# Two of four batches first: the front of the other two is woven into attention

**Profile.** How to read it: one execution, slowest core, us unless ns; L and a number is a source line. 1 busy time by engine, 2 the same in 40 slices (tenths; PEclk the granted TensorE clock), 3 DMA queues, 4 the chain that set the end, 5 groups by cost and what they waited for, 6 DMA issues and landing times.

```text
span 570.6 us, 9594 instructions; the slowest of 8 cores (557.7 to 570.6 us)
## 1 busy us (share of the span) xinstructions
PE 510.5 (89%) x3590; PEld 337.8 (59%) x3590; DVE 344.2 (60%) x730; ACT 238.3 (42%) x647; POOL 266.1 (47%) x251
## 2 busy tenths in 40 slices
PE   4989898968999999569999999989999989999996
PEld 3865576746677776343555556645557545544585
DVE  1576766784445666854566666577664756677243
ACT  1623441244343655242455534445443545355300
POOL 8164321253923310205598875356564267677501
PEclk9999999975556999665799999999999989999999
DMA  7940000022112226200000000000000000000000
GB/s 206 283 120 0 2 1 1 2 64 66 32 38 61 66 65 198 90 1 0 2 1 1 2 1 1 2 7 2 1 1 0 2 9 0 1 2 1 2 1 16
DMA packets 13009, 19.24 MB, mean 34 GB/s; under 512 B 2367, under 2 KB 9232, under 8 KB 12834
## 3 DMA queue, kind: packets, MB, share of 16 engines
q1 hardware_dynamic: 12962, 18.62, 11.3%
HBM read 18.20 MB, written 0.41 MB: 33 GB/s over the span
## 4 chain that ended last, share of the span: by engine, by line
PE 66%; DVE 21%; ACT 6%; issue 4%; DMA 1%; POOL 1%; SPq 0%; POOLq 0%; DVEq 0%; ACTq 0%
PE psum L570 61%; DVE pmax L1353 9%; PE psum L653 3%; ACT probsT L916 1%; DMA a_bo<-in_L_attn_bo 1%; DVE drec L1368 1%; ACT hid L916 1%; PE psum L602 1%; DVE xf_tok L1127 1%; PE psum L743 1%; DVE attn L1127 1%; DVE kblock L1288 1%; DVE stat L1119 1%; ACT q_hl L916 1%; DVE q_hl L1345 1%
## 5 line engine op out<-in xcount | busy, mean ns | idle before, releaser
L916 ACT ACTIVATE prob_ring<-psum 120x400 f32<-120x400 f32 (+2 forms) x224 | 101.2, 468 | 124.8 <-PE psum L570 122.4
L1503 POOL TENSOR_TENSOR scores<-scores,prob_ring 120x800 f32<-120x800 f32 x63 | 118.3, 1877 | 33.3 <-ACT prob_ring L916 30.1
L1353 DVE TENSOR_REDUCE pmax<-psum 100x1 f32<-100x480 f32 (+1 forms) x192 | 113.4, 649 | 15.6 <-PE psum L570 15.1
L570 PE MATMUL psum<-prob_ring,ctx_tok 120*64 120x200 f32 (+1 forms) x768 | 91.0, 360 | 0.0
L570 PE MATMUL psum<-q_hl,hid 128*120 128x400 f16 (+1 forms) x192 | 73.4, 382 | 5.9 <-ACT prob_ring L916 4.7
L570 PEld LDWEIGHTS psum<-prob_ring,ctx_tok 120*64 120x64 f32 (+1 forms) x768 | 48.3, 141 | 29.8 <-issue 13.3
L1503 POOL TENSOR_TENSOR scores<-prob_ring 121x800 f32<-121x800 f32 x16 | 30.0, 1877 | 59.9 <-ACT prob_ring L916 59.9
L570 PEld LDWEIGHTS psum<-q_hl,hid 128*120 128x120 f16 (+1 forms) x192 | 26.2, 136 | 47.3 <-issue 29.5
L570 PE MATMUL psum<-prob_ring 64*96 64x64 f32 (+3 forms) x224 | 48.8, 351 | 4.6 <-ACT score_w L916 3.8
L570 PE MATMUL psum<-q_hm,kblock 65*121 65x400 f16 (+1 forms) x144 | 48.9, 339 | 0.0
L1426 POOL TENSOR_TENSOR kblock<-expq,rows_sb 128x400 f16<-128x400 f16 x32 | 26.5, 851 | 46.6 <-PE psum L570 36.7
(11 more groups left out here) (186 smaller groups left out, 930.9 us busy)
## 6 DMA issues: line engine op xcount, KB each, us to landing
prob_ring<-in_head_w SPq DMA_DIRECT2D x16, 288.0 KB, 2.8
f_W<-in_L_ffn_W SPq DMA_DIRECT2D x2, 1024.0 KB, 11.9
prob_ring<-in_head_w SPq DMA_DIRECT2D x16, 96.0 KB, 2.9
ctx_tok<-in_ctx SPq DMA_DIRECT2D x4, 360.0 KB
a_weights<-in_a_weights SPq DMA_DIRECT2D x1, 1024.0 KB
prob_ring<-in_head_w SPq DMA_DIRECT2D x16, 64.0 KB, 3.0
f_W<-in_L_ffn_w_gate SPq DMA_DIRECT2D x1, 1024.0 KB, 6.0
a_weights<-in_L_ffn_w_up SPq DMA_DIRECT2D x1, 1024.0 KB, 8.0
```

The costliest lines, as they stand in the source:

```text
L570: return nc.tensor.matmul(out, lhsT, rhs, start=start, stop=stop)
L916: return nc.scalar.activation(out, in_, func, **kw)
L1353: V.tensor_reduce(pmax[:, h, p:p + 1], w[0:T, 0:chunk_at((p + 1) * CPIECE) - chunk_at(p * CPIECE)], AX.X, ALU.max).then_inc(sem("work_free ...
L1503: G.tensor_tensor(psums[0:K, :, :], old[0:K, :, :], prob[g % 4][0:K, :, :], ALU.add)\
```

**Starting point.**

- three runs, median (lowest, highest): 604.76 us (569.81, 607.53)
- profiled execution, slowest core: 570.6 us
- other cores of the profiled execution: 557.7 to 567.8 us
- TensorE (PE) busy: 510.5 us, 89%
- weight load of TensorE (PEld): 337.8 us, 59%
- VectorE (DVE): 344.2 us, 60%
- ScalarE (ACT): 238.3 us, 42%
- GpSimd (POOL): 266.1 us, 47%

**Computes.**

```python
x = ln(x + linear_attention(x))                    # a0: elu features, cumulative sums   (ln1)
x = ln(x + causal_attention(x, ctx[:T], heads=16)) # x0: 4 rounds of 4 heads              (ln2)
x = ln(x + W2 @ gelu(0.1 * round(W1 @ x / 0.1)))   # f0                                   (ln3)
x = ln(x + bit_attention(rms(x), heads=32, kv=8))  # a1: quantised weights, 8 rounds of 4 (ln4)
x = ln(x + latent_attention(x, ctx, heads=16))     # softmax over all 1444 positions      (ln5)
x = ln(x + W_down @ (silu(W_gate @ x) * (W_up @ x)))                                    # (final)
```

**Change tried.** Slots 2 and 3 follow slots 0 and 1, one stage behind, only up to `q_x0`. All stages after it are run by slots 0 and 1 alone; those of slots 2 and 3 become items of `ITEMS`: 16 in the opening, then four for each pair of chunks until none is left. The working banks 6 and 7 come free only when the front of slots 2 and 3 has ended. The 48 steps of `prepare_head` are spread over the stages of slots 0 and 1 from the first round of `x0` on. The rounding of the bit weights is done at `xT1` instead of `hid_b`, and two steps that were tied to slot 3 are tied to slot 1.

```diff
-LAG = 1
-LONG_LAG = 3
...
-LATE = [stage for group in GROUPS[len(GROUPS) - LAG:] for stage in group]
+AHEAD = FRONT.index("q_x0") + 1
+LATE = [stage for stage in FRONT[AHEAD:] if "pause" not in str(stage)]
 def front_order():
     taken = 0
-    for g in range(len(GROUPS)):
-        for stage in GROUPS[g]:
-            for j in range(HALF):
-                yield stage, j
-        while taken < g + 1 - lag_of(g):
-            for stage in GROUPS[taken]:
-                for j in range(HALF, SLOTS):
-                    yield stage, j
+    for at, stage in enumerate(FRONT):
+        for j in range(HALF):
+            yield stage, j
+        while taken < min(at, AHEAD):
+            for j in range(HALF, SLOTS):
+                yield FRONT[taken], j
             taken += 1
...
-        ROUND_AT = "hid_b"
-        PREP_FROM = "ln3"
+        ROUND_AT = "xT1"
+        PREP_FROM = ("x0", 0, "scores")
         PREP_TO = "out_a1"
-        PREP_SLOTS = (1, 3)
+        PREP_SLOTS = (0, 1)
...
-        EARLY_KEYS = {(("a1", 2 * n, "values"), SLOTS - 1): n for n in range(NPIECE)}
+        EARLY_KEYS = {(("a1", 2 * n, "values"), HALF - 1): n for n in range(NPIECE)}
...
+            a, b, c, d = [fronts[n:n + 1] for n in range(FRONTS_OPENING + 4 * g, FRONTS_OPENING + 4 * g + 4)]
...
             if p == 0:
-                items = chunks + [("pair", g, 0)] + everything + late
+                items = chunks[:1] + a + chunks[1:] + b + [("pair", g, 0)] + c + everything + d + late
             elif p < PAIRS - 1:
-                items = chunks[:1] + first + chunks[1:] + second + [("pair", g, 0)] + rest + late
+                items = chunks[:1] + first + a + chunks[1:] + second + b + [("pair", g, 0)] + c + rest + d + late
             else:
-                items += [("pair", g, 0), ("context", U, 0)] + chunks + everything
+                items += a + [("pair", g, 0), ("context", U, 0)] + b + chunks + everything + c
                 items += [("query", U + 2, 0)] if U + 2 < NU else []
-                items += late
+                items += d + late
...
+        fronts = [("front", j, stage) for stage in LATE for j in range(HALF, SLOTS)]
+        fronts += [("front_end", j, 0) for j in range(HALF, SLOTS)]
+        FRONTS_OPENING = 16
 def opening():
-            return ends[:1] + [("turn", 0, 0), ("ones", 1, 0)] + late + [("query", 0, 0)] + ends[1:] \
-                + maxima_of(0, 0, UH * NPIECE) + [("row", 0, 0), ("query", 1, 0)] \
-                + [("keys", 1, n) for n in range(NPIECE)] + [("chunk", 0, 0), ("chunk", 1, 0)]
+            items = [("front_end", 0, 0), ("turn", 0, 0), ("ones", 1, 0), ("front_end", 1, 0)] + fronts[0:2]
+            items += [("query", 0, 0)] + fronts[2:4]
+            for n in range(UH * NPIECE // 2):
+                items += maxima_of(0, 2 * n, 2 * n + 2) + fronts[4 + n:5 + n]
...
-        switch = ITEMS.index(("front_end", SLOTS - 1, 0))
+        free_after = {b: ITEMS.index(("front_end", j, 0)) for j, b in enumerate(FRONT_BANKS)}
...
-                free = [b for b in WORK if b != held and (at > switch or b not in LATE_BANKS)]
+                free = [b for b in WORK if b != held and at > free_after.get(b, -1)]
```

More of the change, by code:

```diff
@@ L318, in decoder_kernel @@
         WORK = (3, 4, 5, 6, 7)
-        LATE_BANKS = (5, 6, 7)
-        front_bank = [psum[:, b, :] for b in (0, 5, 6, 7)]
+        FRONT_BANKS = (0, 5, 6, 7)
+        front_bank = [psum[:, b, :] for b in FRONT_BANKS]
         PVC = HPB * T
@@ L475, in decoder_kernel @@
         NORM_AT = {(0, 3): "ln5", (0, 4): "ln5_end", (2, 1): "final", (2, 3): "final_end"}
+        fronts = [("front", j, stage) for stage in LATE for j in range(HALF, SLOTS)]
+        fronts += [("front_end", j, 0) for j in range(HALF, SLOTS)]
+        FRONTS_OPENING = 16
+        assert FRONTS_OPENING + 4 * PAIRS * (2 * UNITS - 2) >= len(fronts)
         def opening():
-            late = [("front", j, stage) for stage in LATE for j in range(HALF, SLOTS)]
-            ends = [("front_end", j, 0) for j in range(SLOTS)]
-            return ends[:1] + [("turn", 0, 0), ("ones", 1, 0)] + late + [("query", 0, 0)] + ends[1:] \
-                + maxima_of(0, 0, UH * NPIECE) + [("row", 0, 0), ("query", 1, 0)] \
-                + [("keys", 1, n) for n in range(NPIECE)] + [("chunk", 0, 0), ("chunk", 1, 0)]
+            items = [("front_end", 0, 0), ("turn", 0, 0), ("ones", 1, 0), ("front_end", 1, 0)] + fronts[0:2]
+            items += [("query", 0, 0)] + fronts[2:4]
+            for n in range(UH * NPIECE // 2):
+                items += maxima_of(0, 2 * n, 2 * n + 2) + fronts[4 + n:5 + n]
+            items += fronts[10:11] + [("row", 0, 0)] + fronts[11:13] + [("query", 1, 0)]
+            for n in range(NPIECE):
+                items += [("keys", 1, n)] + fronts[13 + n:14 + n]
+            return items + [("chunk", 0, 0), ("chunk", 1, 0)]
         def tail():
@@ L780, in take @@
                     pe.wait_ge(sem("work_free"), before[item] + 1)
-                elif bank_of[item] in LATE_BANKS:
-                    need(pe, "ln4", SLOTS - 1)
+                elif bank_of[item] in FRONT_BANKS:
+                    need(pe, "ln4", FRONT_BANKS.index(bank_of[item]))
                 return work_bank(item)
@@ L1393, in _ @@
                     lower_keys(0, k, early_bank(k)).then_inc(sem("early_low"), 1)
-                if (stage, j) == ("hid_a", SLOTS - 1):
+                if (stage, j) == ("hid_a", HALF - 1):
                     ones_row(0)
```

**Effect.** The edit cost 14.0% of the run time.

The changed kernel takes 649.78 us (median of four runs, 648.85 to 674.38); the ratio to the kernel before is 1.1398, 95% interval 1.1364 to 1.1432. The ratio leaves out executions in which some cores of a die hold a lower granted clock: the kernel before then reads about 605 us instead of 570, which is why its median above and its profiled execution (570.6) lie apart.

A forecast was written before the change was run, and what follows sets the result against it. TensorE was taken to bound the kernel; 570.6 - 60 (front) + 50 (moved work) - 8 (opening) - 7 (clock) + 8 (queueing) = 554 us. It predicted 553 us, range 530 to 583.

The forecast's parts named there:

- What bounds the kernel: TensorE in attention: Attention, 320 to 400 us: TensorE bounds the kernel, busy 74.99 of 80 us.
- The front alone ends at 172 us, 60 earlier: Front of two slots: 107 us of TensorE plus 20 of waits from 45 us, ending near 172 instead of 232.
- The moved 50 us are added to attention: Attention: 58 us of TensorE leave the front, roughly 50 at full clock, and lengthen attention; 8 and 7 come off, 8 added.
- Some 8 us of queueing behind maxima on VectorE: Woven stages of slots 2 and 3 queue in order behind maxima, with two working banks fewer: about 8 us added.
- The better clock after it, another 7 us: After the opening, whose wait filled with front stages gives back about 8 us, a better clock gives another 7.
- The way to the other side, 585 us: Half clock in most of the front, woven part stalling at turns: 25 us and more; slower by over 2% 0.15.

**Why the prediction was wrong.**

The main cause: the two pairs of slots no longer share the front, and the attention into which the second pair was woven had no room to hide it. With the weaving undone and nothing else changed back, so that the pairs go through the front one after the other, the kernel took 655.7 us: its attention took 324.9 us as in the kernel before (325.1), and the front from 45 us to the first finished maximum took 283 us instead of 192. With the weave it took 649. So taking the slots by pairs costs 86 us, and the weave gives 6 back. Of the 91 us that the front grew, TensorE's account (core 7) has 63 as longer busy time for nearly the same matmuls, at a granted clock of 0.65 instead of 0.86, and 28 as waits. With only half of the stages taken out of the common front the kernel took 612.6 us, about half of the loss.

- **What bounds the kernel: TensorE in attention.** Right: busy about 94% there. I didn't draw the consequence. An engine with 5 us free in 80 can hide next to nothing of a second chain, it can only run its work in between.
- **"The front alone ends at 172 us, 60 earlier": 107 us of TensorE's work and 20 us of waits from 45 us on.** Wrong: on core 7 the front's last normalisation ended at 200.1 us, 29 earlier than in the kernel before, and of these 22 were left at the first maximum. The term that was mis-sized is the work, not the waits: up to 196.7 us TensorE was busy 133.3 us and idle 18.4. I took the pace of the common front, whose clock was 0.87, and the clock of two slots was 0.68. 807 matmuls took 133.3 us, 165 ns each, where the common front had 121 ns each (162.5 us for 1346); a part of that is the larger share of head preparation among them. The chain itself is long too: with nothing beside it, a round of the second pair in the causal attention took 5.21 us at full clock, TensorE busy 3.9 of them, and a bit-weight round 5.67 at half, TensorE busy 4.8. The eight bit-weight rounds of all four slots together, head preparation between them, took 69 us in the kernel before (at full clock from 157 us on, 14 us after their start). By pairs they took 58.6 (with preparation) and 41.6 us.
- **"The moved 50 us are added to attention", less 15, plus 8.** Wrong, and the larger error: from the first maximum to the end it took 434.2 instead of 325.1 us, 109 more where my terms make 43. On TensorE 80 of these are more busy time (381.5 against 301.4 us, the moved matmuls among it; I had 50 less 7 for the clock), and 29 are waits (I had 8 less 8, that is none).
- **"Some 8 us of queueing behind maxima on VectorE."** The step that failed in the weave. TensorE runs the stages in the order of its program, so whatever waits in the woven chain stops attention, and most of the waits were for the chain's own steps, not for maxima (`pmax`, 6.4 us); whether such a step had itself queued behind maxima on VectorE the list doesn't say. The largest waits of TensorE in the changed kernel on core 7 are, between 180 and 290 us, and then between 290 and 410 us (us in total, times, longest):

```profile
PE psum L592 <- DVE quant L1169: 5.4, 1, 5.4
PE psum L592 <- DVE xf_tok L1117: 4.1, 2, 2.3
PE psum L560 <- DVE pmax L1343: 3.5, 5, 1.1
...
PE psum L643 <- DVE scores L1137: 6.8, 5, 2.6
PE psum L560 <- DVE xf_tok L1117: 4.4, 2, 2.6
PE psum L733 <- DVE kparts L1249: 4.3, 1, 4.3
```

Three successive woven rounds, by the first row maximum of each on VectorE:

```profile
304.72 0.57 DVE L1135 TENSOR_REDUCE rowmax<-psum 100x4 f32<-100x400 f32 x1 [1.45 <-PE psum L560]
...
312.64 0.57 DVE L1135 TENSOR_REDUCE rowmax<-psum 100x4 f32<-100x400 f32 x1
...
323.55 0.57 DVE L1135 TENSOR_REDUCE rowmax<-psum 100x4 f32<-100x400 f32 x1
```

The last of the eight is at 372.30, so a round takes (372.30 - 304.72) / 7 = 9.65 us. Six woven items are one and a half pairs of chunks. Attention alone takes 258.9 us for 15 units of 6 pairs (by its first and last `drec`, 274.3 and 533.2 us in the kernel before), that is 2.88 a pair and 4.32 for one and a half; a round alone takes 5.67 (at half clock). Together 9.99 us one after the other, 9.65 woven: next to nothing is hidden.

- **"The better clock after it, another 7 us."** The other way: the woven stretch had 0.74. There the clock lengthens TensorE's own work, which bounds attention. Eight value matmuls of attention (120 and 121 keys a chunk) at full and at half clock, 21 us apart:

```profile
378.15 0.90 PE L560 MATMUL psum<-prob_ring,ctx_tok 120*64 120x200 f32 x8
...
399.51 1.60 PE L560 MATMUL psum<-prob_ring,ctx_tok 121*64 121x200 f32 x8
```

With the long stages left outside and the rounds woven at half the rate, the granted clock was 0.55 over 100 us of weave and the kernel took 680.4 us, 25 more than with no weave.

- **The way to the other side, 585 us.** Its mechanism (waits, half clock in the front, stalls in the woven part) is what the trace shows; its price of "25 us and more" was far too low, since I took it for either part being a little worse and not for a front that costs half as much again (283 instead of 192 us).

How much of the 87 us is the clock and how much the chain can't be cut cleanly. TensorE's own account on core 7 is 58 us more busy time for the same matmuls and 29 us more waiting. But busy time at half clock also fills waits that the chain would leave anyway: with the gaps of both fronts filled, the mean clock of core 7 rose from 0.818 to 0.858, TensorE's own instructions took 18 us less up to the first maximum, and the span fell by only 3.3 us. That bears on the fronts, and not fully, since in the bit-weight rounds the clock fell to half all the same; for the woven stretch no run held the clock up, so its part there is read from the trace and not shown. Two more things stay untested: the second pair had no head preparation to fill its waits, and no run spread the preparation over both pairs; and no run gave the weave its two working banks back.

**What to carry to other kernels.**

Work that is a long chain of small steps is hidden by its own likes: four independent chains in step cost 192 us here, two and two 283, part of it through the lower clock. Before such a chain is woven into another stage, ask whether the engine that both need has room there, item by item and in order; at 94% busy the weave returned 6 of 130 us. Price the clock of the new mix as well: a stage bound by TensorE that is made to pause by woven stages can lose its full clock for all of its own work.

**What the runs showed of the hardware.**

- The granted clock fell in pauses of TensorE of 3.6 to 5.7 us, and didn't fall in one that was filled with matmuls. Soon after, in that same run, it fell again behind a wait of only 1.22 us. It also stayed at 0.50 for 80 us in which the record has TensorE 99% busy (the changed kernel with filled gaps), and at 0.55 over 100 us at 95% (the slower weave), where attention alone had 0.95 at 95% busy (135.8 of 143 us). A busy share in the record doesn't tell which clock a mix gets. The Trainium skill (TensorE: Matmul & The Clock Gate, "HAM oscillation — how this bites in real kernels") tells of a kernel whose waits for DMA between bursts of matmuls put the clock back to half each time; the falls in the pauses of 3.6 to 5.7 us here, behind VectorE and ScalarE, agree. What gives it back wasn't settled by these runs.
- VectorE's operations on two SBUF operands grew in the woven stretch. The multiplication `hid*cos` took 0.49 us and then 2.16, and the sum behind it 3.18 us (492 ns before), while GpSimd ran its additions; timeline of VectorE, then of GpSimd:

```profile
288.92 0.49 DVE L1241 TENSOR_TENSOR hid<-hid,cos_sb 100x320 f32<-100x320 f32 x1
289.45 3.18 DVE L1243 TENSOR_TENSOR hid<-hid 100x320 f32<-100x320 f32 x1
292.55 2.16 DVE L1241 TENSOR_TENSOR hid<-hid,cos_sb 100x320 f32<-100x320 f32 x1
...
290.41 3.95 POOL L1493 TENSOR_TENSOR scores<-scores,prob_ring 120x800 f32<-120x800 f32 x2
```

  The Trainium skill (SBUF — State Buffer, "Who interferes with whom") says that a VectorE instruction with two SBUF inputs contends with a GpSimd instruction that reads SBUF, and calls what they share an exclusive lock; the trace agrees: of the two additions the second ended at 294.36 us, and the multiplication of 2.16 us at 294.71. It lengthened the woven chain: VectorE's total rose by 22 us with the weave (366.4 against 344.2), and in the run without it was 347.0.
